# Expert results added to the output rows by accumulating indirect DMAs, in place of gathers and sums at the end

### What does this kernel compute?

```python
x = x + xattn(ctx, layernorm(x), b, itok)           # 16 heads of 16, keys and values from the two halves of ctx
z = layernorm(x)
shared = (silu(z @ sw1) * (z @ sw2)) @ sw3          # 256 -> 512 -> 256
probs = softmax(z @ rw + rb)
w, idx = top_k(probs, 2); w = w / w.sum()
gates = sum(w[..., None] * one_hot(idx, 8))
eout = (silu(z @ ew1[e]) * (z @ ew2[e])) @ ew3[e]   # for each expert e
x = x + shared + sum_e(eout[e] * gates[..., e])
```

### What was edited?

The attention output goes straight to the output rows. Each row in the lists has two more columns, its gate and its token number, so a row has 258 numbers instead of 256; for this the stage that feeds the scatters is loaded twice (one copy for each choice), and the gates are worked out in the attention phase, for two sequences at a time. In the expert phase GpSimd reads both columns of each tile, ScalarE multiplies the result by the gate while it copies it out of PSUM, and GpSimd adds it to the output rows by indirect DMAs that accumulate, 128 rows each. GpSimd waits until the additions of a tile have landed before it goes on. Unused rows of the lists point to 512 spare output rows. The shared tiles are added in the same way, with the gate 1. The gathers, the sums, the stores of routed results and the stores of finished rows are gone.

```diff
             for c in range(2):
-                count(v.scalar_tensor_tensor(self.sel[:, c], self.rank[:, self.tiles(m), :], float(c), self.row[:],
-                                             ALU.is_equal, ALU.mult))
-            done(27)
-            count(v.tensor_reduce(self.slot_f[:], self.sel[:], AX.X, ALU.add))
-            done(28)
-            count(v.tensor_copy(self.slot_idx[:, :, self.tiles(m)], self.slot_f[:]))
+                for kind, of in enumerate((self.row[:], self.logits[:, self.tiles(m), :])):
+                    count(v.scalar_tensor_tensor(self.sel[:, c, kind], self.rank[:, self.tiles(m), :], float(c), of,
+                                                 ALU.is_equal, ALU.mult))
+            done(29)
+            count(v.tensor_reduce(self.slot_f[:].rearrange("p c n k -> p (c n k)"),
+                                  self.sel[:].rearrange("p c n k e -> p (c n k) e"), AX.X, ALU.add))
+            done(30)
+            count(v.tensor_copy(self.slot_idx[:, :, self.tiles(m)], self.slot_f[:, :, 0, :]))
+            wait_for(dve, self.exp_ready, m)
+            count(v.tensor_tensor(self.diff[:], self.slot_f[:, 1, 1, :], self.slot_f[:, 0, 1, :], ALU.subtract))
...
+    def exponent(self, act, m):
+        act.wait_ge(self.step, self.STEPS * (m + 1))
+        wait_for(act, self.gate_part, 3 * m)
+        self.nc.scalar.activation(self.ex[:], self.diff[:], ACT.Exp).then_inc(self.exp_ready, 1)
+
+    def load_stage(self, sp, p, rows):
+        for c in range(2):
+            sp.dma_start(self.stages[:, p, c], rows).then_inc(self.stage_ld[p], 16)
...
+        if p == 0:
+            hold(pool, self.passed, self.exp_ready, i + 1)
+            g.tensor_scalar(self.total[:], self.ex[:], 1.0, None, ALU.add).then_inc(self.gate_part, 1)
+            hold(pool, self.passed, self.gate_part, 3 * i + 1)
+            g.tensor_tensor(self.gates[:, 0], self.total[:], self.minus_one[:], ALU.pow).then_inc(self.gate_part, 1)
+            hold(pool, self.passed, self.gate_part, 3 * i + 2)
+            g.tensor_tensor(self.gates[:, 1], self.ex[:], self.gates[:, 0], ALU.mult).then_inc(self.gate_part, 1)
+            hold(pool, self.passed, self.gate_part, 3 * i + 3)
+        hold(pool, self.passed, self.stage_ld[p], 32 * (i + 1))
+        g.tensor_copy(self.stages[:, p, :, :, self.sh.D], self.gates[:, :, J * p:J * p + J]).then_inc(self.gate_in, 1)
         hold(pool, self.passed, self.idx_ready, 2 * i + p + 1)
+        hold(pool, self.passed, self.gate_in, 2 * i + p + 1)
         for c in range(2):
             for j in range(J):
                 g.indirect_dma_start(xn_rows, bass.IndirectOffsetOnAxis(ap=self.idx[p][:, c, j:j + 1], axis=0),
-                                     self.stages[:, p, j, :], None).then_inc(self.scattered[p], 16)
-
-
-def attention_phase(nc, sh, rt, x, ctx, itok, att_b, rw, rb, x2_dram, xn_dram, slots_dram, ident, first_rows, first_w, first_split):
+                                     self.stages[:, p, c, j, :], None).then_inc(self.scattered[p], 16)
...
-                    sp.dma_start(rows_of(x2_dram, before), x2[:]).then_inc(x2_st, 16)
+                    sp.dma_start(rows_of(out, before), x2[:]).then_inc(x2_st, 16)
...
+                    hold(pool, passed_pool, xn_st, 16 * (b - 1))
+                    g.tensor_copy(xn[:, :, TOKEN], rt.token_i[:, bass.ds(J * (b - 1), J)]).then_inc(xn_token, 1)
...
                 for s in range(U):
+                    if s == 7 and old and p == 0:
+                        rt.exponent(act, i - 2)
...
+                row, used, read = sp.snap(row), sp.snap(n - 1), sp.snap(2 * (n - 1))
+                hold(sp, passed_sp, turned, used)
+                wait_for(sp, meta_ready, read)
...
-            def store_routed(n, p, w):
-                row, is_ready = sp.snap(entry(n, ROW, sh.TAIL0 - w)), sp.snap(2 * n + 2)
-                sp.wait_ge(y_ready, is_ready)
-                sp.dma_start(rows_of(slots_dram, row, w), y_out[p][:, 0:w // P, :]).then_inc(y_st[p], 16)
...
-            def combine_load(i, p, ahead=True):
-                g = 2 * i + p
-
-                row = sp.snap((g + LIST + sh.SPARES) * T if ahead else g * T)
-                stored = sp.snap(16 * (i + (ROUTED + p) // 2 + 1) if ahead else 16 * (i + 1))
-                tokens, used = sp.snap(g * T), sp.snap(g - 1)
-                wait_for(sp, res_ready, used)
-                sp.dma_start(x2[p][:], rows_of(x2_dram, tokens)).then_inc(comb_ld[p], 16)
-                sp.wait_ge(y_st[1 - p if ahead else p], stored)
...
-            def gather_rows(idx, buf):
-                for c in range(2):
-                    for n in range(GROUP):
-                        g.indirect_dma_start(picked[c][buf][:, n, :], None, slots_dram[0:sh.SPARE0, :],
-                                             bass.IndirectOffsetOnAxis(ap=idx[:, c, n:n + 1], axis=0))\
-                            .then_inc(gathered[buf], 16)
...
+            def meta(i, p, w):
+
+                c = w // P
+                hold(pool, passed, rows_ld[p], 16 * i + 16)
+                g.tensor_copy(gate_of[p][:, 0:c], rows[p][:, 0:c, D]).then_inc(meta_ready, 1)
+                g.tensor_copy(idx[p][:, 0:c], rows[p][:, 0:c, TOKEN]).then_inc(meta_ready, 1)
+
+            def add(i, p, w, part):
+
+                n, m = 2 * i + p, w // P // 2
+                for k in range(2):
+                    hold(pool, passed, y_ready, 2 * n + k + 1)
+                    if k == 0:
+                        hold(pool, passed, meta_ready, 2 * n + 2)
+                    for c in range(m * k, m * k + m):
+                        g.indirect_dma_start(out, bass.IndirectOffsetOnAxis(ap=idx[p][:, c:c + 1], axis=0),
+                                             y_out[p][:, c, :], None, compute_op=ALU.add).then_inc(added, 16)
+                hold(pool, passed, added, added_by(n + 1, part))
+
+            def tile(i, p, part, w_before=T, w3=False, w_after=T):
+
+                before, after = ((i - 1, 1), (i, 1)) if p == 0 else ((i, 0), (i + 1, 0))
+                add(*before, w_before, part)
+                if w3:
+                    w3_part(*after)
+                if w_after:
+                    meta(*after, w_after)
...
-            def put(i, p, w, store):
-                n = 2 * i + p
-                wait_for(act, y_st[p], 16 * i)
+            def put(i, p, w):
+                n, m = 2 * i + p, w // P // 2
+                act.wait_ge(meta_ready, 2 * n + 2)
                 for k in range(2):
                     act.wait_ge(y_done, 2 * n + k + 1)
-                    m = w // P // 2
-                    a.copy(flat(y_out[p][:, m * k:m * k + m, :]), y[:, k, 0:m * D]).then_inc(y_ready, 1)
-                if store is not None:
-                    act.wait_ge(y_ready, 2 * n + 2)
-                    act.dma_start(rows_of(slots_dram, (n + store) * T), y_out[p][:]).then_inc(y_st[p], 16)
-
-            def tile(i, p, w=T, w_before=T, w_after=T, first=False, final=False, store=None, kept_after=False):
+                    for c in range(m):
+                        at = m * k + c
+                        last = a.activation(y_out[p][:, at, :], y[:, k, c * D:(c + 1) * D], ACT.Copy,
+                                            scale=gate_of[p][:, at:at + 1])
+                    last.then_inc(y_ready, 1)
...
-            def combine(i, p):
-
-                k = 2 * i + p
-
-                def weigh(c):
-                    if c == 0:
-                        dve.wait_ge(comb_ld[p], 32 * i + 32)
-                        dve.wait_ge(gathered[p], 16 * 2 * GROUP * (i + 1))
-                        wait_for(dve, out_st[p], 16 * i)
-                    wait_for(dve, part_ready, GROUP * (2 * k + c))
-                    for n in range(GROUP):
-                        to = x2[p] if c == 0 else res[p]
-                        v.scalar_tensor_tensor(res[p][:, n, :], picked[c][p][:, n, :],
-                                               gates[:, c, bass.ds(k * GROUP + n, 1)], to[:, n, :],
-                                               ALU.mult, ALU.add).then_inc(part_ready, 1)
-
-                def add_shared():
-                    dve.wait_ge(part_ready, GROUP * (2 * k + 2))
-                    v.tensor_tensor(res[p][:], res[p][:], ys[p][:], ALU.add).then_inc(res_ready, 1)
-
-                return (lambda: weigh(0)), (lambda: weigh(1)), add_shared
-
-            def finish_last():
-                dve.wait_ge(weighed, 1)
-                for h in range(2):
-                    half = slice(h * GROUP // 2, (h + 1) * GROUP // 2)
-                    dve.wait_ge(y_ready, 2 * (N - 1) + h + 1)
-                    v.tensor_tensor(res[2][:, half, :], res[2][:, half, :], y_out[0][:, half, :], ALU.add).then_inc(res_ready, 1)
-
-            def tile(i, p, w=T, w_before=T, w_after=T, final=False, between=(), group=(), kept_after=False):
...
+            rt.exponent(act, PAIR)
```

(104 more changed lines are left out.)

188 lines of the change are left out of this document (65 added, 123 removed).

### What did one profiled run look like?

One profiled execution on the slowest core, in us unless ns is written; L12 is line 12 of the kernel. 1 busy time (PEld: TensorE's weight loads), 2 busy tenths in 40 slices (PEclk: granted clock), 3 DMA queues, 4 the chain that ended last, 5 costly groups with the idle time before them and its releaser, 6 DMA issues.

```text
span 1795.0 us, 38496 instructions
## 1 busy us (share of the span) xinstructions
PE 1646.6 (92%) x12020; PEld 1333.4 (74%) x12020; DVE 1287.5 (72%) x2890; ACT 1003.8 (56%) x1787; POOL 584.9 (33%) x867
## 2 busy tenths in 40 slices
PE   5999989999999999847999999999998888999998
PEld 4666656666666666636889898888888888878987
DVE  6889898889888888936555556565556666566666
ACT  3766666666666666723555555555555556433332
POOL 4335554445555445424000000000001221576453
PEclk9999898888888888968999999999999999999999
DMA  5234333333333333416444444444435546577665
GB/s 194 89 112 131 120 126 118 119 126 121 108 128 117 117 120 121 145 65 214 158 154 152 140 160 132 165 137 166 142 133 183 175 165 204 159 231 246 195 206 176
DMA packets 200952, 267.71 MB, mean 149 GB/s; under 512 B 13628, under 2 KB 154940, under 8 KB 200892
## 3 DMA queue, kind: packets, MB, share of 16 engines
q1 hardware_dynamic: 180684, 225.51, 38.0%
q0 software_dynamic: 12288, 33.57, 5.5%
q10 hardware_dynamic: 7920, 7.87, 1.3%
HBM read 175.93 MB, written 90.96 MB: 149 GB/s over the span
## 4 chain that ended last, share of the span: by engine, by line
PE 44%; issue 4%; POOL 2%; DVE 2%; ACT 2%; DMA 2%; SPq 0%; ACTq 0%; DVEq 0%; POOLq 0%
PE y L1319 15%; PE gate L1298 13%; PE up L1298 13%; PE tp_e L1281 2%; POOL picked L1226 2%; ACT w_hi L1370 1%; DVE res L1467 1%; DVE h_full L1489 1%; DMA w_raw<-in_L_ffn_ew 1%; POOL slot_rows L261 1%; DMA slot_rows<-stages,idx_s 0%; ACT h_hi L1394 0%; DVE h_lo L1493 0%; DMA stages<-xn_rows 0%; DMA slot_rows<-y_out 0%
## 5 line engine op out<-in xcount | busy, mean ns | idle before, releaser
L564 DVE TENSOR_REDUCE negm<-s_ps 128x2 f32<-128x512 f32 x512 | 328.3, 682 | 47.2 <-PE s_ps L795 45.1
L733 ACT ACTIVATE prob<-st_ps 128x512 f32<-128x512 f32 x512 | 283.4, 617 | 24.5 <-PE st_ps L807 22.4
L1212 POOL TENSOR_TENSOR w_lo<-w_raw,w_hi 128x1024 fp32r<-128x1024 f32 x15 | 35.5, 2366 | 657.2 <-ACT w_hi L1370 657.2
L1319 PE MATMUL y<-w_hi,h_hi 128*128 128x256 f32 x824 | 239.0, 290 | 7.7 <-DVE h_lo L1493 7.7
L1493 DVE TENSOR_TENSOR h_lo<-h_full,h_hi 128x512 fp32r<-128x512 f32 (+1 forms) x236 | 178.1, 755 | 90.1 <-ACT h_hi L1394 90.1
L1394 ACT CAST h_hi<-h_full 128x512 fp32r<-128x512 f32 (+1 forms) x236 | 133.7, 566 | 188.9 <-DVE h_full L1489 188.9
L1319 PE MATMUL y<-w_lo,h_hi 128*128 128x256 f32 x824 | 238.2, 289 | 0.0
L1319 PE MATMUL y<-w_hi,h_lo 128*128 128x256 f32 x824 | 237.7, 289 | 0.0
L795 PE MATMUL s_ps<-k_rows,q_rows 64*128 64x256 f32 x1024 | 179.3, 357 | 53.2 <-DVE negm L564 49.7
L1388 ACT ACTIVATE act_g<-gate 128x512 f32<-128x512 f32 (+1 forms) x236 | 128.2, 543 | 173.6 <-PE up L1298 173.6
L795 PEld LDWEIGHTS s_ps<-k_rows,q_rows 64*128 64x128 f32 x1024 | 106.4, 202 | 150.6 <-DVE negm L564 80.3
(11 more groups left out here) (193 smaller groups left out, 3531.4 us busy)
## 6 DMA issues: line engine op xcount, KB each, us to landing
w_raw<-in_L_ffn_ew SPq DMA_DIRECT2D x129, 512.0 KB, 4.5
slot_rows<-zeros SPq DMA_DIRECT2D x43, 512.0 KB, 3.1
c_in<-in_ctx SPq DMA_DIRECT2D x32, 512.0 KB, 3.3
rows<-slot_rows SPq DMA_DIRECT2D x28, 512.0 KB, 3.8
slot_rows<-y_out SPq DMA_DIRECT2D x28, 512.0 KB, 2.9
x_in<-in_x SPq DMA_DIRECT2D x32, 256.0 KB, 2.7
x_res<-in_x SPq DMA_DIRECT2D x32, 256.0 KB, 2.9
x_rows<-x SPq DMA_DIRECT2D x32, 256.0 KB, 3.2
```

The costliest lines, as they stand in the source:

```text
L564: v.tensor_reduce(negm[:, j, mine], s_ps[:, a * HALF:(a + 1) * HALF].rearrange("p (h s) -> p h s", h=2), AX.X, ALU.max, negate=True).then_ ...
L733: a.activation(prob[:, s % 4, cols], st_ps[:, cols], ACT.Exp).then_inc(exp_done, 1)
L1319: last = t.matmul(y[:, k, c * D:(c + 1) * D], a[:, hc, tok:tok + P], b[:, at:at + D], start=(m == 0), stop=(m == 3 * HC - 1))
```

### What were the times without the change?

| | us |
|---|---|
| median of 3 runs | 1797.79 (1793.17 to 1798.72) |
| profiled execution | 1796.85 |
| its span | 1795.0 |
| busy: TensorE (PE) | 1646.6 (92%) |
| busy: VectorE (DVE) | 1287.5 (72%) |
| busy: ScalarE (ACT) | 1003.8 (56%) |
| busy: GpSimd (POOL) | 584.9 (33%) |

### Faster or slower?

The edit cost 4.8% of the run time.

| | before | after |
|---|---|---|
| median, us | 1797.84 (4 runs) | 1882.72 (4 runs, 1881.14 to 1887.19) |
| ratio to before, 95% interval | | 1.0482 [1.0455, 1.0508] |
| span of the profiled execution, us | 1795.0 | 1882.3 |
| VectorE busy, us | 1287.5 | 1206.2 |
| GpSimd busy, us | 584.9 | 864.7 |

The change makes the kernel 85 us slower. VectorE does 81 us less and GpSimd 280 us more. In the chain of waits the down projections that answer to the earlier trace rows are these (start us, duration us, engine, tile, line, count); the last one waits, in its middle, for the last part of its input, so its row holds 39 of 48 matmuls, as it did before.

What follows compares the result with a forecast made beforehand. The prediction took TensorE to set the pace in the shared tiles, where the change acts most. Its terms, -14 + 3 + 3 + 5 = -3 us, led from 1797.8 to 1794 us, 8 in 10 between 1780 and 1812.

Steps and rivals of the forecast that it cites:

- Attention phase: Attention phase: extra selections, sums and five small GpSimd operations put 0.3 us per pair on the path, 5 us over 16 pairs.
- 256-row tiles: Half tiles: GpSimd adds before splitting the third weight, so next weights are asked for some 3 us later, within their slack.
- if an accumulate lands about as fast as a scatter: Half tiles: condition for the later weight requests to fit in their slack; a scatter's landing is put at 2.4 us.
- Shared tiles: Shared tiles at the end: without gathers and sums, 14 us come back, 8.8 of them lost between down projections.
- these two terms: End of the shared tiles: 3.9 us to regain in the last interval and 1.6 us in the last projection.
- End: Behind the last projection: two indirect issues of about 1.05 us each with their landing add about 3 us.
- Start of the experts: Start of the experts: the last scatters wait for a second stage load and the gates, another 3 us.
- The strongest way to the other side: Accumulates take twice a scatter's time, weights of 15 half tiles come 1.5 us late each, GpSimd stalls attention rows: 1818 us.

### Why the prediction missed the time

The forecast was 1794 us, 3 less than before; the kernel took 85 more. The main cause of the 85 us is work and waiting on GpSimd, an engine that looked idle (33% busy before). Two stages lose 44 us each.

- **Attention phase: forecast +5 us, measured +43.9.** The forecast took a share of VectorE's and GpSimd's additions as path, 0.3 us for each pair of sequences. That step failed. Four small GpSimd operations ahead of its scatters, 2.4 us for each pair, stretch the pair from 47.9 to 51.4 us. With them alone taken out of the changed kernel the last attention output came at 784.4 us, as early as before the change (785.6; 829.5 with them); with them alone put into the kernel before, on constants, it came at 825.0 us and the kernel took 1842.0 us. Without VectorE's and ScalarE's gate work it came at 818.3 us, so that part is the smaller one. The lost time shows as TensorE's: the same matmuls of six pairs are busy for 284.7 us instead of 264.6, at a granted clock of 0.81 instead of 0.89, a mean of stretches at 2.4 and at 1.2 GHz; idle time is the same within 1.3 us. VectorE's busy time there grew by 2.3 us only, with 18 instructions more, so stretched VectorE operations are not the cause. With the GpSimd operations alone in the kernel before, 14.3 of the 19.8 us lost in six pairs were busy time and 5.5 idle time. The Trainium skill (TensorE: Matmul & The Clock Gate, What's actually happening) says that "the default state is throttled, and activity releases the throttle"; the trace agrees: in one pair the clock fell from 2.4 to 1.2 GHz within 4 us in which TensorE was busy for 2.75 us. With the GpSimd work taken out the mean came back to 0.90. How the GpSimd work makes the slow stretches longer stays open: recorded waits for GpSimd are few (VectorE waited 3.2 us in six pairs for its reciprocal roots).
- **256-row tiles: forecast no loss "if an accumulate lands about as fast as a scatter", measured +43.8.** The condition failed: the additions landed 8.3 us after their issue, against 2.4 for a scatter before, and GpSimd waits for that before it splits the third weight and reads the columns that release the next load. Its round of issues, landing, split and columns is 15.4 us, longer than the 12.3 us that a tile took before, and so it sets the tile. The additions land late in good part because the same round releases 1.5 MB of weights beside them: asked for apart from the weights they landed in 3.8 us, and plain scatters in the same place still took 5.9. With the landing waited for only ahead of the next addition, 29.5 of the 43.8 us came back; with it waited for behind the split and the weights asked for ahead of the rows, 25.5; without the adding, 33.1. In the first two of these GpSimd hardly waits for landings any more. What stays there has the size of VectorE's small subtractions, which GpSimd's split now blocks for longer: 1.18 and 1.20 us in the mean against 0.93 before. A wait for the landing is needed: the Trainium skill (DMA: Bandwidth & Descriptors, Rules for kernel authors) says that an accumulating DMA reads its destination and writes it later, so that another write in between is lost, and tells authors to wait for the earlier DMA; no run here shows such a loss, since every addition waited.
- **Shared tiles: forecast -14 us, measured -12.7.** The mechanism was right: the hand-over to gathers and sums is gone, and the projections keep their 17.5 us. Up to the projection before the last one, where 8.8 us were counted as lost, 8.4 came back (234.0 us before, 225.6 after). The rest was counted as 3.9 us ahead of the last projection and 1.6 in it, from a row that begins only with its tenth matmul. Ahead of that row 1.6 came back (18.40 to 16.78 us) and in it 2.7 (7.39 to 4.72 us, with a granted clock of 0.62 before and 1.00 after), so these two terms were sized wrongly, and the errors partly cancel.
- **End: forecast +3 us, measured +9.9** (from the end of the last projection, 3.9 before, 13.8 after). This term failed too. Two issues of 1.05 us were counted; three stand behind the last projection, 1.86 us apart. Then 2.3 us pass until they have landed, and 4.9 us more in DRAIN, GpSimd's closing instruction, which wasn't in the sum at all.
- **Start of the experts: forecast +3 us for a second load of the stage and the gates, measured +2.0.** The size is near; no run separates the two waits.
- **The strongest way to the other side** was named by mechanism, additions that land late and GpSimd work that stalls the attention rows, and priced at 1818 us. That is 24 us above the forecast; the two together cost 87.7 us. A late landing was counted as 1.5 us for each of 15 tiles; it entered a closed round, and these tiles lost 2.9 us each.

### What carries over to other kernels?

Before work is moved to an engine that is idle on average, write down its round in each stage, with every wait that it would do in order, and compare it with the stage's period: a wait that another engine could do in passing is time of that engine's round. An in-order engine that waits for a landing holds up everything behind it, so the wait belongs right ahead of what needs it, and not behind what caused it. Small operations of 0.2 to 1.1 us are not small ahead of something that each row needs: here 2.4 us of them lengthened a pair by 3.5 us; where TensorE's clock swings between its levels, their price is to be measured and not taken as their length.

### What did the runs show of the hardware?

- An indirect DMA of 128 rows of 1 KB that adds is issued in 1.56 us, one that only writes in 1.11 us in the same place. The additions went in packets of 1 KB; the scatters of the attention phase, and the plain scatters in place of the additions, went in packets of about 4 KB.
- GpSimd and VectorE block one another. A VectorE subtraction of 0.43 us took 2.89 us beside GpSimd's split, and GpSimd's two column copies took 1.19 us each beside VectorE's split of the other weights but 0.22 and 0.18 in the kernel that waits for the landing behind the split, where that split of VectorE did not run beside them. The Trainium skill (SBUF — State Buffer, SBUF: two separate sides) says that the two engines share one pair of ports, for VectorE where it reads two inputs from SBUF beside a GpSimd operation that reads SBUF, and that whichever starts first keeps it for the whole instruction while the other blocks; these rows agree.
- GpSimd's DRAIN at the end of the kernel takes 4.9 us behind freshly landed additions, and no other engine has work left beside it. From the trace's records, start and duration in us:

```
after:  1877.10 0.02 GpSimd EVENT_SEMAPHORE (additions landed)
after:  1877.19 4.92 GpSimd DRAIN
after:  1882.16 0.02 GpSimd EVENT_SEMAPHORE
before: 1774.39 15.52 GpSimd DRAIN (beside the last gathers and the last projection)
```
